# Causal attention with an FP4 feed-forward gate: the attention loop over groups of three heads, written out

**Profile.** One profiled execution on the slowest core, in us unless ns is written; L12 is line 12 of the kernel. 1 busy time (PEld: TensorE's weight loads), 2 busy tenths in 40 slices (PEclk: granted clock), 3 DMA queues, 4 the chain that ended last, 5 costly groups with the idle time before them and its releaser, 6 DMA issues.

```text
span 3729.0 us, 83690 instructions
## 1 busy us (share of the span) xinstructions
PE 3314.9 (89%) x20964; PEld 1464.3 (39%) x20964; DVE 3302.5 (89%) x4879; ACT 2797.3 (75%) x7772; POOL 1764.3 (47%) x3454
## 2 busy tenths in 40 slices
PE   3988889898799999999999999999999999999997
PEld 2645556565233333333333333333333333333332
DVE  7549999999799999999999999999998999999993
ACT  1432222222599999999999999999999999999996
POOL 3337777777144444444444444444444444444444
PEclk9999999999699999999999999999999999999999
DMA  4760000000400010000111111111111111111110
GB/s 145 230 197 0 0 0 0 0 0 0 124 25 25 25 36 25 25 25 24 31 36 27 28 28 28 40 28 28 28 27 34 35 27 28 28 28 40 28 26 32
DMA packets 127824, 143.56 MB, mean 38 GB/s; under 512 B 22528, under 2 KB 106624, under 8 KB 127360
## 3 DMA queue, kind: packets, MB, share of 16 engines
q1 hardware_dynamic: 127360, 138.03, 13.1%
HBM read 86.84 MB, written 50.33 MB: 37 GB/s over the span
## 4 chain that ended last, share of the span: by engine, by line
ACT 24%; PE 23%; issue 17%; DVE 7%; ACTq 1%; POOL 1%; DVEq 0%; SPq 0%; DMA 0%; POOLq 0%
ACT ps_scan L1215 14%; ACT probs L1231 9%; PE ps_scan L1120 9%; PE ps_t L1144 7%; DVE negmax L1082 7%; PE ps_o L1165 6%; PE ps_o L1171 1%; ACTq L1213 1%; ACT lower L1250 0%; POOL masked L1013 0%; DVE r_sb L1089 0%; PE ps_o L1169 0%; ACTq L1227 0%; DVEq L1081 0%; ACT nrows L1222 0%
## 5 line engine op out<-in xcount | busy, mean ns | idle before, releaser
L1082 DVE TENSOR_REDUCE negmax<-ps_scan 128x1 f32<-128x512 f32 (+1 forms) x3456 | 2473.1, 781 | 206.8 <-PE ps_scan L1120 173.7
L1013 POOL TENSOR_TENSOR masked<-probs,causal 128x128 f32<-128x128 f32 x2048 | 879.5, 454 | 1370.2 <-ACT probs L1231 1339.1
L1120 PE MATMUL ps_scan<-kT,qT 96*128 96x512 bf16 x4096 | 1394.3, 394 | 121.3 <-issue 73.1
L1231 ACT ACTIVATE probs<-ps_t 128x512 f32<-128x512 f32 (+3 forms) x2560 | 1329.0, 562 | 154.6 <-PE ps_t L1144 152.6
L1215 ACT ACTIVATE ps_scan<-ps_scan,negmax 128x512 f32<-128x512 f32 (+3 forms) x2304 | 1397.4, 612 | 35.9 <-DVE negmax L1082 32.0
L1144 PE MATMUL ps_t<-qT,kT 99*128 99x512 bf16 (+3 forms) x2560 | 918.5, 360 | 92.9 <-ACT probs L1231 51.5
L1165 PE MATMUL ps_o<-probs,v 128*32 128x384 f32 (+2 forms) x6912 | 700.7, 420 | 0.0
L1120 PEld LDWEIGHTS ps_scan<-kT,qT 96*128 96x128 bf16 x4096 | 366.8, 99 | 535.4 <-ACT ps_scan L1215 254.0
L1215 ACT ACTIVATION_READ_ACCUMULATOR ps_scan<-ps_scan,negmax 128x1 f32 x2304 | 530.8, 230 | 0.0
L1144 PEld LDWEIGHTS ps_t<-qT,kT 99*128 99x128 bf16 x2560 | 246.9, 97 | 678.5 <-ACT probs L1231 482.9
L1169 PE MATMUL ps_o<-masked,v 128*32 128x128 f32 x2048 | 400.1, 277 | 1.1 <-POOL masked L1013 1.1
(11 more groups left out here) (129 smaller groups left out, 2725.6 us busy)
## 6 DMA issues: line engine op xcount, KB each, us to landing
qk_parts<-parts SPq DMA_DIRECT2D x96, 256.0 KB, 3.7
qT<-qk_parts SPq DMA_DIRECT2D x384, 64.0 KB, 2.6
kT<-qk_parts SPq DMA_DIRECT2D x384, 64.0 KB, 2.7
v_rows<-vout SPq DMA_DIRECT2D x16, 1024.0 KB, 5.1
v<-v_rows SPq DMA_DIRECT2D x64, 256.0 KB, 2.8
xg<-in_L_attn_content_dram SPq DMA_DIRECT2D x4, 2048.0 KB, 17.9
x_again<-in_L_attn_content_dram SPq DMA_DIRECT2D x4, 2048.0 KB, 16.2
out_dram<-xg SPq DMA_DIRECT2D x64, 128.0 KB, 2.2
```

What stands on the lines that cost most here:

```text
L1013: pool.tensor_tensor(masked[:, j % PROW, a, :], probs[:, j % PROW, j, :], causal[:, a], ALU.mult).then_inc(mask_ready, 1)
L1082: dve.tensor_reduce(negmax[:, n, b, q:q + 1], ps_scan[:, in_scan(k)], AX.X, ALU.max, negate=True).then_inc(max_ready, 1)
L1120: last = pe.matmul(ps_scan[:, at:at + BANK], qT[n][0:PR, q * P:(q + 1) * P], kT[n][0:PR, keys:keys + BANK], start=True, stop=True)
L1231: act.activation(probs[:, j % PROW, a:a + tiles, :].rearrange("p t q -> p (t q)"), ps_t[bank][:, 0:tiles * P], ACT.Exp).then_inc(turn_read, 1)
```

**Starting point.**

| what | before |
|---|---|
| time, median of 3 runs | 3741.82 us (3731.31 to 3742.45) |
| span of the profiled execution, first to last instruction | 3729.0 us |
| median less span | 12.8 us |
| busy: PE, DVE, ACT, POOL | 89%, 89%, 75%, 47% of the span |
| attention, first to last `negall` | 995.4 to 3671.5 us |

**Computes.**

```
Q, K, V = xn@Wq, xn@Wk, xn@Wv            # 16 heads of 16 features
alpha   = softmax(Q K^T / 4) over all 2048 keys, then the entries above the diagonal set to 0
s       = alpha @ V
g       = silu( FFN(xn) )                # FFN: fp4-rounded inputs and weights, gate, up, down
out     = x + s * g
```

**Patch.** The loop in `steps` goes. Every one of the 66 steps is written out with an integer step number, in the same order, on every engine. Matmuls, activations, reductions, DMAs and waits are those of before; register arithmetic for the counts, the loop's counter and its branch are no longer there, since all counts and addresses are constants. SP's stores of output tiles come in the same steps, 20 to 61, as before.

```diff
--- before.py
+++ after.py
@@ -898,16 +898,10 @@
             def known(i):
                 step(i, i % BUFS, [(i - b) // BUFS + 1 for b in range(3)])
 
-            known(0)
-            known(1)
-            for first, last in ((0, OUT_LOOP), (OUT_LOOP, LOOPS)) if store else ((0, LOOPS),):
-                with eng.Fori(first, last) as j:
-                    for n in range(BUFS):
-                        step(BUFS * j + n + 2, (n + 2) % BUFS, [j + (n + 2 - b) // BUFS + 1 for b in range(3)])
-                        if first:
-                            store(BUFS * j + n + 2, BUFS * j + (n - BUFS * OUT_LOOP))
-            for i in range(BUFS * LOOPS + 2, BH + 2):
+            for i in range(BH + 2):
                 known(i)
+                if store and 2 + BUFS * OUT_LOOP <= i < 2 + BUFS * LOOPS:
+                    store(i, i - 2 - BUFS * OUT_LOOP)
 
         block = ctx.enter_context(nc.Block())
```

**After the run.** The edit saved 2.8% of the run time.

| | before | after |
|---|---|---|
| time, median of 4 runs | 3741.50 us (3731.31 to 3742.45) | 3634.71 us (3633.17 to 3635.89) |
| span of the profiled execution | 3729.0 us | 3631.5 us |

The ratio of after to before is 0.9718, with a 95% interval of 0.9706 to 0.9730: 106.8 us less on the medians. The forecast was 3641 us, with 101 us to be saved.

The account below looks back on a forecast made before the run. PE, DVE and ACT were all near their limits in attention, yet stopped together at 19 loop branches. Span 3729.0 less 101.0 is 3628.0; plus 12.8 to the median, 3641 us, range 3626 to 3662.

Parts of the forecast that it names:

- The back edges go: Attention loop: each of 19 taken branches costs 5.35 us net on the path, 101.6 us in all.
- The clock: PE after a taken branch: some 1.5 us of each edge's 5.35 is time at 1.2 GHz, after PE stood still.
- The cause: PE's 3.85 us stall at the loop's branch: the top of the body must be fetched from memory.
- The steps as straight code: Attention steps written out: 40.88 us each, 60 take 2452.8 us in place of 2553.8, saving 101.0.
- the 41.1 that was allowed: Sign to check in the attention steps: all of DVE's negall reductions 40.7 to 41.1 us apart.
- the slow rival: Written-out attention steps: about 120 instruction block fetches each stall PE as an edge does, 4283 us; chance 0.03.
- the growth of steps without pauses: Attention steps lose the pauses' catching up and grow 0.5 us each, 30 us lost, 3671 us; partial gain's chance 0.06.
- The register operations: Loop's register arithmetic on ACT and DVE, 74 and 129 us of sequencer time: hidden behind engine work, zero gain.
- SP and POOL: Loads, stores and POOL's work in the attention steps: both engines have slack, zero gain.
- The sum to the median: Whole kernel: predicted span 3628.0 us plus 12.8, the gap from the profiled span to the median, gives 3641.
- The scatter and the range: Whole kernel: uneven edges make up to 24 us between runs, gone in straight code; range 3626 to 3662 us.
- two thirds of 30: Range's upper end: the nearer part of the partial-gain case, where 0.5 us a step over 60 steps is lost.

**Why the prediction was right.**

*The back edges go.* The forecast was 5.35 us an edge and 101.0 to 101.6 us in all; the loop's stretch lost 103.4, 5.44 an edge. That the three stalls lie side by side and are, for the most part, paid once is shown by the three kernels with one loop each.

*The clock.* The 1.5 us an edge at 1.2 GHz was what 5.35 leaves over the stall of 3.85, and its mechanism holds: the loop on PE alone costs 1.2 us an edge more than its stall, beside a clock of 0.50, and with PE's body moved the clock stays at 1.00 behind the first edge. It also tells the edges of the kernel before apart. The step of 45.63 us has a granted clock of 0.96:

```profile
1158.50:1204.10 45.60, 40.03 (x283) 15.19 (x283) 39.50 (x57) 40.16 (x117) 18.25 (x46) 0.96 0.10 26
```

The next step with an edge takes 46.70 us at 0.93 (1285.9 to 1332.6 us), although its branch is shorter, 3.62 us against 3.91.

*The cause.* "The top of the body has to come from memory" was an inference from one block in the queue. The hinted loop shows it for ACT and DVE, the hinted and moved one for PE. The Trainium skill (Runtime: NRT & Kernel Launch, Instruction fetch mechanics) says that a taken branch whose target is not in the window forces a fetch before execution can go on; the trace agrees and gives 3.77 us on PE.

*The steps as straight code.* 40.88 us was taken from two steps; the 60 steps take 40.84, all but three of them 40.82 to 40.84. The three are 41.18, just above the 41.1 that was allowed, and twice 40.94. Neither the slow rival (a stall at each of 135 blocks) nor the growth of steps without pauses came.

*The register operations.* Taken as zero. The loop with the hint and the moved body has them all, and its steps without an edge take 40.75 to 40.82 us, no longer than straight code, but for the loop's first step (41.64).

*SP and POOL.* Taken as zero, and it is.

*The sum to the median* is the step that failed: "I take the execution for one of the two longer runs and add the 12.8". The profiled run of after took 3633.64 us for a span of 3631.5, so 2.1 us lie around a span, and 1.7 to 2.1 in the other kernels here. The profiled execution of before was then the run of 3731.31 us (3729.0 + 2.3). From there the sum would have given 3630, and the pair differs by 97.7 us, not 101. That the median lands 6 us from the forecast is so in part by luck: the other runs of before were at 3741 to 3742. No trace of such a run was taken, so what it did in its extra 10 us stays open.

The 3.4 us ahead of the steps lie in the feed-forward stage. From DVE's first write of a gate to its last it takes 644.7 us before and 648.2 after: every second tile takes 10.50 us before and, mostly, 10.62 after, with the same operations. Why is open; the kernel with loops on POOL and SP alone has 10.50 again. Other kernels here with the same early stages end step 1 anywhere from 1035.9 to 1039.3 us. The 2.6 us behind the steps go with the clock: PE is busy 32.84 us before and 35.53 after with the same 320 matmuls, at a granted clock of 0.86 and 0.82.

*The scatter and the range.* The narrower scatter was forecast, with the edges as its reason. The four runs of after do lie within 3 us, but the five of the kernel with loops on POOL and SP alone, which has none of these edges, lie within 7.1, and the nine of before beside them within 9.0. So it is not shown that the edges make the scatter. The ends of the range do not come out of their terms: 3641 less 7 and 10 is 3624, not 3626, and 3641 plus 7 and two thirds of 30 is 3668, not 3662. The measured 3634.71 us lies inside either.

**What to carry to other kernels.**

Time a loop by the ends of its steps on one engine: one step in three that is 5 us longer says more than busy shares of 90%. The branch's own row can be short (45 ns on ACT) while the engine stands still; look at the next operation behind it. If several engines stop together, undo it on all of them or expect little; where code size matters, a body twice as long, or a hint with PE's body placed so that it does not end just behind the start of a block, gets half or nearly nine tenths of it.

**What the runs showed that was not expected.**

The same loop costs 92 us on PE alone, 76 on DVE alone, 27 on ACT alone and nothing on POOL and SP; on ACT the trace shows the engine at work for some 2 us behind its sequencer's branch. A hinted branch still waits for a sequential block fetch that began just ahead of it: 1.87 us against 0.36 when PE's body was moved so that its last block was entered earlier.
